# One clip moved ahead of a batch's statistics on VectorE, and two filler matmuls taken out on TensorE

## The diff under test

On VectorE `clip` 1 stands directly behind `clip` 0, ahead of `half` 0 and `stats2` 3; before, it stood behind `stats2` 3. On TensorE the two filler matmuls ahead of `total` 0 are gone; the seven behind it stay.

```diff
 PE_STEPS = [
...
-    ("late_fill", 2), ("total", 0), ("late_fill", 7), ("up1_early", 0), ("up1_early", 1), ("x2T", 3), ("up1_early", 2),
+    ("total", 0), ("late_fill", 7), ("up1_early", 0), ("up1_early", 1), ("x2T", 3), ("up1_early", 2),
...
 DVE_STEPS = [
...
-    ("x2lo", 1), ("alpha", 3), ("norm2", 2), ("sum", 7), ("res", 3), ("mean", 0), ("x2lo", 2), ("clip", 0), ("half", 0),
-    ("stats2", 3), ("clip", 1), ("norm2", 3), ("clip", 2), ("x2lo", 3), ("clip", 3), ("sum", 8),
+    ("x2lo", 1), ("alpha", 3), ("norm2", 2), ("sum", 7), ("res", 3), ("mean", 0), ("x2lo", 2), ("clip", 0), ("clip", 1), ("half", 0),
+    ("stats2", 3), ("norm2", 3), ("clip", 2), ("x2lo", 3), ("clip", 3), ("sum", 8),
```

## The computation

```python
def ternary_quant(w):
    s = jnp.mean(jnp.abs(w))
    return jnp.clip(jnp.round(w / s), -1.0, 1.0) * s
# attention: x [32,100,512], ctx [32,361,512], per batch
scores  = einsum('bsd,bmd->bsm', layernorm(x), ctx) / sqrt(512), masked
x       = x + tanh(g_xattn) * einsum('bsm,bmd->bsd', softmax(scores), ctx)
# ffn: hidden 1365, weights made ternary
xn      = layernorm(x)
g       = silu(xn @ ternary_quant(w1).T) * (xn @ ternary_quant(w3).T)
out     = x + tanh(g_ffn) * (g @ ternary_quant(w2).T)
```

## The kernel as it stood

| what | value |
|---|---|
| time, median of 2 runs | 88.71 us |
| the profiled execution: its time, its span | 88.9 us, 86.9 us (slowest core, 6) |
| TensorE busy | 81.1 us, 93% |
| VectorE busy | 56.4 us, 65% |
| ScalarE busy | 46.8 us, 54% |
| GpSimd busy | 22.5 us, 26% |
| chain that ended last | TensorE 75%, DMA 9%, VectorE 9%, issue 2%, ScalarE 1% |
| spans of the 8 cores | 86.0 to 86.9 us |
| granted TensorE clock, mean of each core | 0.997 to 1.000 |

### Its profile

One profiled execution on the slowest core, in us unless ns is written; L12 is line 12 of the kernel. 1 busy time (PEld: TensorE's weight loads), 2 busy tenths in 40 slices (PEclk: granted clock), 3 DMA queues, 4 the chain that ended last, 5 costly groups with the idle time before them and its releaser, 6 DMA issues.

```text
span 86.9 us, 1397 instructions; the slowest of 8 cores (86.0 to 86.9 us)
## 1 busy us (share of the span) xinstructions
PE 81.1 (93%) x480; PEld 49.3 (57%) x480; DVE 56.4 (65%) x124; ACT 46.8 (54%) x82; POOL 22.5 (26%) x43
## 2 busy tenths in 40 slices
PE   5999969999999999968999999999999999999980
PEld 3768525545477444636755566555655666665670
DVE  0240457394769999985699989999599744502350
ACT  2302040260348089891899999994958599200000
POOL 5981073110083102002000000000789626600000
PEclk9999999999999999999999999999999999999999
DMA  1989999999999999999999516655200000001322
GB/s 17 204 215 283 316 314 255 350 354 365 350 333 294 314 356 314 332 303 292 365 343 327 211 24 100 100 91 66 10 0 0 8 0 0 0 8 71 117 94 94
DMA packets 12712, 16.48 MB, mean 190 GB/s; under 512 B 9057, under 2 KB 9954, under 8 KB 12066
## 3 DMA queue, kind: packets, MB, share of 16 engines
q1 hardware_dynamic: 12560, 16.40, 62.6%
q10 hardware_dynamic: 146, 0.00, 0.1%
HBM read 14.76 MB, written 0.82 MB: 179 GB/s over the span
## 4 chain that ended last, share of the span: by engine, by line
PE 75%; DMA 9%; DVE 9%; issue 2%; ACT 1%; SPq 1%; DVEq 0%
PE Ub L729 29%; PE Ub L752 13%; DMA x_in<-x 9%; PE Ub L646 6%; PE Ub L660 6%; PE Rb L729 5%; PE Sb L752 4%; PE Ub L622 3%; PE Sb L660 3%; PE Rb L646 3%; DVE x2lo L570 2%; DVE x_rows L553 2%; DVE bn L478 2%; PE Ub L698 1%; ACT x2hi L437 1%
## 5 line engine op out<-in xcount | busy, mean ns | idle before, releaser
L729 PE MATMUL Ub<-x2hi,wq 128*128 128x400 f16 (+3 forms) x88 | 25.5, 310 | 1.3 <-DVE x2lo L570 1.0
L729 PE MATMUL Ub<-x2lo,wq 128*128 128x400 f16 (+3 forms) x88 | 25.6, 310 | 0.0
L393 POOL TENSOR_TENSOR w_region<-gf,w_region 128x400 f16<-128x400 f32 (+1 forms) x11 | 10.4, 971 | 25.1 <-ACT w_region L469 25.1
L729 PEld LDWEIGHTS Ub<-x2hi,wq 128*128 128x128 f16 (+1 forms) x88 | 8.8, 101 | 6.6 <-DVE x2lo L570 1.6
L752 PE MATMUL Ub<-w_region,w_raw 128*128 128x400 f16 (+5 forms) x88 | 12.2, 291 | 0.0
L729 PEld LDWEIGHTS Ub<-x2lo,wq 128*128 128x128 f16 (+1 forms) x88 | 8.7, 100 | 4.4
L752 PEld LDWEIGHTS Ub<-w_region,w_raw 128*128 128x128 f16 (+1 forms) x88 | 8.2, 97 | 4.4
L478 DVE BATCH_NORM_STATS2 bn<-x_in 100x6 f32<-100x512 f32 x4 | 2.8, 691 | 9.0 <-DMA x_in<-x 9.0
L609 PE MATMUL Rb<-shares 128*128 128x256 f16 x39 | 7.1, 365 | 1.0 <-POOL shares L345 1.0
L469 ACT ACTIVATE w_region<-gf 128x400 f16<-128x400 f32 (+1 forms) x11 | 5.5, 530 | 2.9 <-DVE gf L595 2.9
L432 ACT ACTIVATE xT<-Ub 128x400 f32<-128x400 f32 x4 | 2.0, 499 | 8.6 <-PE Ub L622 8.6
(11 more groups left out here) (86 smaller groups left out, 130.3 us busy)
## 6 DMA issues: line engine op xcount, KB each, us to landing
ctx_n_region<-ctx_n SPq DMA_DIRECT2D x4, 768.0 KB, 14.9
ctx_t_region<-ctx_t SPq DMA_DIRECT2D x3, 722.0 KB, 9.9
w_raw<-w SPq DMA_DIRECT2D x2, 1024.0 KB, 23.9
ctx_t_region<-w SPq DMA_DIRECT2D x2, 1024.0 KB, 18.0
w_region<-w SPq DMA_DIRECT2D x1, 1280.0 KB, 21.3
x_in<-x SPq DMA_DIRECT2D x4, 224.0 KB, 9.3
w_region<-w SPq DMA_DIRECT2D x1, 768.0 KB, 22.4
resT<-x_blocks SPq DMA_DIRECT2D x12, 64.0 KB, 2.2
```

The source lines that it names most:

```text
L393: pool.tensor_tensor(glo[own, c, :], gf[c % HRING][own, :], ghi[own, c, :], ALU.subtract).then_inc(glo_ready, 1)
L729: last = pe.matmul(Ub[pos % NU][0:cols, first:end], wq[n][:, at:at + cols], part[:, d, first:end], start=d == 0 and part is x2hi, stop=d = ...
```

## On the chip

The kernel now needs 0.84% more time.

The changed kernel takes 89.56 us (median of 12 runs, 89.37 to 90.84) where the kernel before takes 88.87 us (median of 11 runs, 88.6 to 89.45). The ratio is 1.0084, 95% interval 1.0055 to 1.0113, so the change costs 0.75 us (0.0084 x 88.87), between 0.49 and 1.00. That is slower beyond the uncertainty of the measurement, and within 2%. The medians are 0.69 us apart. The time lies just above the range on record, 88.9 to 89.5. The medians and ranges here take in every run, while each ratio and its interval leave out the runs that count as slow, one of the changed kernel (90.84 us) and, further down, one each of the kernel before (89.92), of the move alone (103.1) and of two clips ahead (93.02).

The account below looks back on a forecast made before the run. The prediction took TensorE to bound the kernel from about 42.2 us on. Its terms, 0.6 minus 0.1, made the end 0.5 us later, for a forecast of 89.2 us, range 88.9 to 89.5.

Parts of the forecast that it names:

- shift by 0.6 us: On VectorE, half 0 begins near 38.4 us instead of 37.77; statistics, GpSimd's power and norm2 3 shift by the same 0.6 us.
- its rival that the rounding ends earlier: On ScalarE, rounding 1 ends earlier than reckoned (about 38.15 us), so no slowdown, end at 88.7 us; no separate chance given.
- The 0.3 us gap between the first two products: On TensorE, this gap goes, but TensorE then stands before x2T 3, waiting for norm2 3, so it only moves.
- 0.1 us of the 0.6 is absorbed ahead of the transposes: Norm2 3 ends near 40.93 us, its transposes begin near 40.97 instead of 40.47, leaving a delay of 0.5 us.
- Nothing later takes the delay back: Behind the last batch's low half, TensorE bounds the kernel, so the end moves by as much as x2lo 3.
- the rival of slack in the weight stages: TensorE or the slowest core has slack there, so no slowdown, end at 88.7 us; no separate chance given.
- The two fillers give nothing: Ahead of total 0 on TensorE: removal gains nothing, as mean 0 begins behind the last residual, ending at 36.40 us regardless.
- A lower granted clock of TensorE as the risk: After the longer idle stretch before x2T 3, a lower granted clock would give 91 us; no separate chance given.

## Looking back

### Why the prediction was right on the main mechanism, and wrong in one step and on the size

The main cause of the slowdown: VectorE works its list in order, and the moved step, clip 1 (the clip of the second chunk of the first weight), has to wait for ScalarE's second rounding. Ahead of the last batch's statistics this wait (0.32 us) and the clip itself (0.29 us) put everything behind them 0.61 us later, and the last batch's low half, which TensorE waits for, with it. With this move alone, fillers kept, the kernel took 89.58 us against 89.01 for the kernel before, run beside it (ratio 1.0069, so 0.61 us), and the stretch from the mean of the first weight (mean 0, on VectorE) to the last piece of the output grew from 48.02 to 48.63 us on every core, the same as with the full change.

- **The prediction had VectorE wait for the rounding, and the small step behind it (half 0), the statistics, the power on GpSimd and the last batch's normalisation (norm2 3) shift by 0.6 us: right.** Clip 1 begins 1.77 us behind mean 0, where the prediction reckoned 1.74, so its rival that the rounding ends earlier is not met. Half 0 begins 1.97 us behind mean 0 instead of 1.36, norm2 3 3.98 instead of 3.37. The page "DVE: scalar operands, raw-bit mode, write accounting and state across instructions" of the Trainium skill, in "Flops that outlive an instruction", calls VectorE's queue one in-order queue. The trace agrees: half 0 needs nothing of the clip, and still it begins only 0.20 us behind the clip's start.
- **The 0.3 us gap between the first two products that TensorE makes for the three finished batches only moves: right.** TensorE's wait of 0.3 us there vanished and a wait of 0.92 us for norm2 3 appeared ahead of the last batch's transposes.
- **0.1 us of the 0.6 is absorbed ahead of the transposes, which leaves 0.5 us: wrong. This is the step that failed.** The prediction put the end of norm2 3 at 40.93 us and the transposes at 40.97, 0.04 behind it, although in the kernel before they began 0.14 us behind it (40.33 to 40.47). Those 0.14 us are not a queue on TensorE that a later norm2 3 can use up: after the change, with TensorE idle for 0.92 us, the transposes again begin 0.14 us behind the end of norm2 3 (40.72 to 40.86), and it is 0.14 to 0.15 with the idle stretches of 0.67 and 2.09 us in two further orders of the list (clip 1 behind half 0, and clips 1 and 2 ahead). It is the time from one engine's end to the other's start. In the kernel before, TensorE came free of its own products at about the same moment, which hid this. So the whole shift passes through: 0.61 us instead of 0.5.
- **Nothing later takes the delay back: right.** TensorE waits for nothing behind the last batch's low half, and the 0.61 us reaches the last piece on all eight cores. So the rival of slack in the weight stages that the waits don't show is not met either.
- **The two fillers give nothing: right.** With them alone taken out the kernel took 88.84 us against 89.01 (interval of the ratio 0.9965 to 1.0014). The product that adds up the sums still began 0.62 us behind the transposes of the third batch, since ScalarE's last sum sets it, and mean 0 began behind the last residual.
- **A lower granted clock of TensorE as the risk: not met here, and real with a longer idle stretch.** After the change the granted clock stayed at 1.00 in the stage, with 0.92 us idle. With clip 2 moved ahead as well TensorE idled for 2.1 us, in the profiled run four cores fell to 1.2 GHz for some 3 us, and the kernel took 92.14 us.
- **The predicted time, 89.2 us with 88.9 to 89.5, missed 89.56.** The sum was 88.71 + 0.5 = 89.21, which leaves 0.35 us. The largest part, 0.16, is the start: 88.71 us was the median of 2 runs, and 11 runs gave 88.87. The failed step is 0.11. With that step put right alone the sum would be 89.32, still inside the range; with both it is 89.48. The 0.08 us that remain, or the 0.14 between 0.61 and the 0.75 of the ratio, are inside the interval (0.49 to 1.00); no view shows a place for them between mean 0 and the end, and whether they are real stays open.

The size of the loss follows the delay of the statistics, which confirms the cause. With clip 1 behind half 0 but still ahead of the statistics, half 0 runs inside the wait and the stretch from mean 0 to the last piece is 48.37 us, 0.35 more than before; with clip 1 ahead of half 0 it is 48.63, 0.61 more; with clips 1 and 2 ahead it is 49.79 on the cores with full clock, 1.77 more. In each case the last piece was late by as much as the statistics, within 0.01 us. TensorE does its work in the same order in the first two cases, so that order isn't what costs. In whole runs only the last case is far from the others: with a delay of 0.35 us the kernel took 89.41 us (ratio 1.0065, interval 1.0031 to 1.0099), which its own time doesn't tell from 0.61.

### What to carry to other kernels

An engine that works its list in order should not reach a step before that step's input is due while work on the critical path stands behind it: put the consumer of a slow neighbour into a wait that the engine has anyway, as the clip had here between the statistics and the power. To see whether a gap on the bounding engine is worth closing, look at the next thing it waits for; a gap ahead of another wait is only moved. And before a delay is discounted by the time between a producer's end and a consumer's start, check that this is slack of the consumer and not the time of the handover, which here stayed at 0.14 us.

### What the runs showed of the hardware that was not expected

- The stretch from mean 0 to the last piece is the same within 0.02 us on all cores of a run at full clock (48.01 to 48.02 us before), while the moment at which the cores reach mean 0 is spread over 0.9 us (35.53 to 36.41 us), as much as their spans (86.0 to 86.9). So the spread between the cores of that run is made ahead of this stage; between runs no trace compares it. Differences of 0.3 us are read far better from such a stretch than from whole runs.
- Behind the same idle stretch of 2.1 us four of eight cores, not all, fell to the lower clock in the profiled run, and not at the same point: on cores 2 and 3 within 0.05 us of the start of the transposes, on core 4 0.8 us behind it, and on core 5 1.7 us behind it, with the transposes and the next products run at full clock in between (1.00 from 42 to 44 us and 0.52 from 44 to 45). These moments are read from stretches of 0.1 us. The cost was 1.28 to 1.60 us of a kernel of 92 us.
- A mean granted clock of 0.981 also stood on one core in one of the 27 runs of the kernel before (core 1, span 87.8 us where the next longest had 87.0). No trace of that run was kept, so what TensorE did before stays open; in the runs of the full change no core was below 0.996.
